# Reordering a four-layer image network's issue: convolution steps, gate products, the last norm's statistics, an inverse transform's input and GpSimd's kernel matrices

### Which function is being tuned?

```python
# layer 0: mixture-of-experts inverted residual block
rw = softmax(relu(mean(x) @ r_w1.T + r_b1) @ r_w2.T + r_b2)
out = silu(_bn(einsum('oc,bchw->bohw', exp_w, x)))         # expansion to 576 planes
kern = einsum('be,eckl->bckl', rw, dw_w)                   # each image's own 5x5 kernels
out = silu(_bn(_dwconv_per_sample(out, kern)))
z = silu(out.mean((2, 3)) @ se_w1.T + se_b1)               # squeeze
sc = sigmoid(z @ se_w2.T + se_b2)                          # gate
out = einsum('boc,bchw->bohw', einsum('be,eoc->boc', rw, pw_w), out * sc[:, :, None, None])
x = x + _bn(out)
# layer 1: local attention over a 7x7 window of v = _gn(x), top 8, layer norm, two products
x = x + L1(_gn(x))
# layer 2 on tokens t: Fourier mixing, then a product pair in fp8 (q8)
X = fft(relu(_bn(_ln_t(t) @ w1.T)), axis=1)
xr = relu(X.real * rd - X.imag * idg + rb); xi = relu(X.imag * rd + X.real * idg + ib)
t = t + _bn(ifft(xr + 1j * xi).real @ w2.T)
t = t + q8_ffn(_ln_t(t), L2_ffn)
# layer 3: linear attention, then a product pair in fp8
t = t + lin_attn(_ln_t(t)); t = t + q8_ffn(_ln_t(t), L3_ffn)
```

### Which lines change?

It keeps every operation and changes where they are issued. On TensorE five of the first ten convolution steps come behind `rest(0)`, the five gate products are spread between the expansions 4 to 7, five steps stand between them and the projection, and the later `conv` calls are renumbered; `mixed` part 0 (the cosine part) is projected after the sine part's inverse transform. VectorE takes `token_stats` of the last norm before the last mixing operation, and the finished image's bias and residual after the group norm. ScalarE empties expansions 4 to 7 in one go before the gate's tanh. GpSimd builds five matrices ahead (`AHEAD`) in place of six.

```diff
-WSLOTS = 6
+WSLOTS, AHEAD = 6, 5
 # sync: the store of the finished image
                         if a:
                             move_rows(2)
-                        if store: (wait ffn1_out; dma_start out <- xw)
                         if a:
                             ...
                             move_sums(0)
                             move_rows(4)
+                        if store: (wait ffn1_out; dma_start out <- xw)
+                        if a:
                             move_sums(1)
 # tensor
+                        conv(5)
+                        rest(0)
                         conv(10)
-                        rest(0)
-                        excite(0)
+                        excite()
                         expand((4,))
-                        excite(1)
-                        expand((5, 6, 7))
+                        gate((0,))
+                        expand((5,))
+                        gate((1,))
+                        expand((6,))
+                        gate((2, 3))
+                        expand((7,))
+                        gate((4,))
+                        conv(15)
                         project(range(0, 2))
-                        conv(16)
+                        conv(20)
                         (gn_group product)
-                        conv(24)
+                        conv(26)
                         (v turned)
-                        conv(35)
+                        conv(37)
                         (xn turned)
-                        conv(37)
+                        conv(39)
                             for t in range(NT):
                                 if t == 2:
-                                    conv(39)
+                                    conv(41)
                                     ...
                                 if t >= 2:
-                                    conv(40 + t * 3 // 2 - 2)
+                                    conv(40 + t * 4 // 3)
...
+                        filter_out(1)
                         expand((0, 1))
                         inverse(1, range(NFT))
-                        inverse(0, (0,))
-                        expand((2, 3))
+                        filter_out(0)
+                        expand((2,))
                         rest(15)
-                        inverse(0, (1, 2))
+                        expand((3,))
+                        inverse(0, (0, 1, 2))
                         rest(16)
 # scalar
-                        keep("E", (4, 5))
+                        keep("E", (4, 5, 6, 7))
                         gate(1)
-                        keep("E", (6, 7))
...
+                        filter_out(1)
                         rest(14)
                         keep("E", (0, 1))
+                        filter_out(0)
                         (odd_k[1])
-                        keep("E", (2, 3))
+                        keep("E", (2,))
                         rest(15)
+                        keep("E", (3,))
 # vector
-                        if store: (y16 + bias; xw += y16), behind scale_projections
+                        if store: (y16 + bias; xw += y16), behind gn_out
...
                                 dve.scalar_tensor_tensor(D, imag, im, P, ALU.mult, ALU.subtract)...
+                                if half_c == 1 and c:
+                                    token_stats("ffn1", PD, st2, mv2)
                                 (spec[:, 4, half_c, :] <- D, Q)
 # gpsimd, matrices of the next image
                                         if b:
-                                            gp.wait_ge(ready["mixed"], at["mixed"] + 4)
+                                            gp.wait_ge(ready["mixed"], at["mixed"] + 3)
+                                    if p == 2 and b:
+                                        gp.wait_ge(ready["sides"], at["sides"] + 3)
...
-                        matrices(range(WSLOTS, 8))
+                        matrices(range(AHEAD, 8))
...
-                        matrices(range(WSLOTS), of_next=True)
+                        matrices(range(AHEAD), of_next=True)
```

More of the change, by code:

```diff
@@ L400, in _ @@
                             move_rows(2)
-                        if store:
-                            sp.wait_ge(ready["ffn1_out"], at["ffn1_out"] + 1)
-                            sp.dma_start(out[bass.ds(i - 3, 1)].rearrange("o c t -> (o c) t"), xw[:]).then_inc(ready["stored"], 16)
                         if a:
@@ L408, in _ @@
                             move_rows(4)
+                        if store:
+                            sp.wait_ge(ready["ffn1_out"], at["ffn1_out"] + 1)
+                            sp.dma_start(out[bass.ds(i - 3, 1)].rearrange("o c t -> (o c) t"), xw[:]).then_inc(ready["stored"], 16)
+                        if a:
                             move_sums(1)
@@ L420, in _ @@
                             if a:
-                                sp.wait_ge(ready["matrices"], at["matrices"] + PAIRS - WSLOTS)
+                                sp.wait_ge(ready["matrices"], at["matrices"] + PAIRS - AHEAD)
                             for s in range(RIN):
@@ L480, in conv @@
                                         pe.wait_ge(ready[f"rows_moved{p // 4}"], at[f"rows_moved{p // 4}"])
[L481 to L484, removed]
+                                    if nth and p < AHEAD:
+                                        pe.wait_ge(ready["first_matrices"], at["first_matrices"] - AHEAD + p + 1)
+                                    if p >= AHEAD:
+                                        pe.wait_ge(ready["matrices"], at["matrices"] + p - AHEAD + 1)
                                     if p % 2 == 0:
@@ L526, in expand, with excite @@
                                 ins.then_inc(ready["expand"], 1)
-                        def excite(k):
-                            if b and k == 0:
+                        def excite():
+                            if b:
                                 pe.wait_ge(ready["dw_out"], at["dw_out"] + 1)
@@ L538, in excite, with gate @@
                                 m.then_inc(ready["se_h"], 1)
-                            elif b:
+                        def gate(ns):
+                            if b:
                                 pe.wait_ge(ready["se_z"], at["se_z"] + 1)
-                                for n in range(NB):
+                                for n in ns:
                                     m = pe.matmul(PB[0:128, 1, n * C:(n + 1) * C], cst["se_w2"][:, n * 128:(n + 1) * 128],
                                                   z[:, 0:1].to_broadcast([RED, C]), start=True, stop=True)
-                                m.then_inc(ready["se_logit"], 1)
+                                if n == NB - 1:
+                                    m.then_inc(ready["se_logit"], 1)
                         def project(rows):
@@ L812, in _, with filter_out @@
                         rest(14)
[L813 to L822, removed]
+                        def filter_out(part):
+                            if not b:
+                                return
+                            pe.wait_ge(ready["mixed"], at["mixed"] + 4 - part)
+                            for k, (k0, fn) in enumerate(FTILES):
+                                for half_c in (0, 1):
+                                    m = pe.matmul(PC[0:fn, part, k * C:(k + 1) * C],
+                                                  spec[:, 4 + part, half_c, k0:k0 + fn], cst["f_w2"][:, half_c, :],
+                                                  start=(half_c == 0), stop=(half_c == 1))
+                            m.then_inc(ready["projected"], 1)
                         def inverse(part, js):
@@ L827, in inverse @@
                                 return
+                            if part == 1:
+                                pe.wait_ge(ready["differences"], at["differences"] + 4)
                             pe.wait_ge(ready["U"], at["U"] + 2 - part)
@@ L1100, in _, with filter_out @@
                             keep("C", (8,))
-                        if b:
-                            for part in (1, 0):
+                        def filter_out(part):
+                            if b:
                                 act.wait_ge(ready["projected"], at["projected"] + 2 - part)
@@ L1243, in rest @@
                                 return
[L1244 to L1250, removed]
+                            if k == 6:
+                                token_stats("la", PD, st2, mv2)
+                                shift_tokens("la", mv2, r2[:], nm2[:])
+                                layer1_out()
+                                scale_tokens("la", xt2, PD, r2[:], nm2[:])
+                            elif k == 14:
+                                shift_tokens("ffn1", mv2, r2[:], nm2[:])
+                                scale_tokens("ffn1", xt2, PD, r2[:], nm2[:], tiles=8)
                             elif k in (2, 3, 4, 16, 17, 18):
@@ L1272, in _ @@
                         scale_projections()
```

(13 more changed lines are left out.)

### What did one profiled run look like?

The page is one execution under the profiler, slowest core; times in us unless marked ns, Lnnn a source line. Parts: engine busy times, 40 slices in busy tenths (PEclk is TensorE's granted clock), DMA queues, the critical chain, the costliest instruction groups (busy, mean ns, idle before and its releaser), DMA issues. The chain is left out here.

```text
span 6596.4 us, 130244 instructions
## 1 busy us (share of the span) xinstructions
PE 6265.0 (95%) x47744; PEld 4326.6 (66%) x47744; DVE 4390.2 (67%) x14119; ACT 3614.3 (55%) x8525; POOL 2423.5 (37%) x2576
## 2 busy tenths in 40 slices
PE   4899999999999999999989999999999999999986
PEld 3666666666666666666666666666666666666664
DVE  1567666676667667667666676676677666666664
ACT  2455555555555555555555555555555555555553
POOL 3333343343343343343333433433433333333420
PEclk9999999999999999999999999999999999999996
DMA  4232332332332332332332332332332332333320
GB/s 100 50 75 60 69 79 60 69 79 60 69 79 60 69 79 60 69 79 60 69 73 55 77 75 56 77 76 55 77 77 54 77 73 58 77 67 63 78 44 6
DMA packets 775593, 443.58 MB, mean 67 GB/s; under 512 B 383985, under 2 KB 762115, under 8 KB 774946
## 3 DMA queue, kind: packets, MB, share of 16 engines
q1 hardware_dynamic: 774946, 435.15, 31.3%
HBM read 23.76 MB, written 19.27 MB: 7 GB/s over the span
## 5 line engine op out<-in xcount | busy, mean ns | idle before, releaser
L1486 POOL TENSOR_TENSOR wmat<-c_diag,kerg 128x320 f32<-128x320 f32 x2304 | 2073.9, 933 | 2643.5 <-issue 1230.4
L491 PE MATMUL PA<-hR,wmat 128*64 128x196 f32 x23040 | 2203.9, 335 | 75.8 <-PEq L1517 59.2
L491 PEld LDWEIGHTS PA<-hR,wmat 128*64 128x64 f32 x23040 | 1539.5, 136 | 696.9 <-issue 426.2
L554 PE MATMUL PB<-accC,wps 128*96 128x448 f32 (+3 forms) x1280 | 477.5, 515 | 16.0 <-DVE wps L1163 16.0
L871 ACT ACTIVATE accR<-PA 128x392 f32<-128x392 f32 x576 | 286.0, 497 | 335.9 <-PE PA L491 326.6
L520 PE MATMUL PA<-xcur,c_exp_w 96*128 96x392 f32 x1024 | 432.2, 538 | 7.6 <-ACT h1p L881 1.3
L881 ACT ACTIVATE h1p<-PA,bn 128x392 f32<-128x392 f32 x512 | 338.4, 677 | 175.6 <-PE PA L520 169.4
L1505 POOL TENSOR_TENSOR v<-enh,x 96x784 f32<-96x784 f32 x64 | 120.1, 1877 | 787.5 <-DVE enh L1380 787.5
L937 ACT ACTIVATE room<-PD 128x784 f16<-128x784 f32 x320 | 262.8, 821 | 256.2 <-PE PD L458 256.2
L1342 DVE TENSOR_TENSOR big<-PC,c_mask 112x308 f32<-112x308 f32 (+2 forms) x448 | 200.4, 447 | 304.2 <-PE PC L699 304.2
L554 PEld LDWEIGHTS PB<-accC,wps 128*96 128x96 f32 (+1 forms) x1280 | 192.0, 165 | 307.0 <-issue 207.9
(11 more groups left out here) (229 smaller groups left out, 11340.7 us busy)
## 6 DMA issues: line engine op xcount, KB each, us to landing
hR<-h1p SPq DMA_DIRECT2D x1024, 106.0 KB, 2.3
hR<-h1p SPq DMA_DIRECT2D x512, 212.0 KB, 4.9
accC<-accR SPq DMA_DIRECT2D x512, 196.0 KB, 3.5
hR<-h1x SPq DMA_DIRECT2D x512, 53.0 KB, 4.5
kerg<-kernp SPq DMA_DIRECT2D x512, 50.0 KB, 2.4
xcur<-in_x SPq DMA_DIRECT2D x64, 294.0 KB, 5.1
out_dram<-xw SPq DMA_DIRECT2D x64, 294.0 KB, 6.3
accC<-accR SPq DMA_DIRECT2D x128, 98.0 KB, 2.6
```

The costliest lines, as they stand in the source:

```text
L491: ins = pe.matmul(PA[64 * t:64 * t + 64, bank("C", q), p % 2 * CW:(p % 2 + 1) * CW], wmat[:, p % WSLOTS, t, dx].rearrange("p c r -> p (c r ...
L554: m = pe.matmul(PB[0:C, r, 0:ACOL[r]], wps[0:kept, n, :], data, start=(n == 0), stop=(n == NB - 1))
L1486: m = gp.tensor_tensor(wmat[:, p % WSLOTS, t], cst["diag"][:].unsqueeze(1).unsqueeze(3).to_broadcast([128, K5, GC, ROUT]), taps.unsqueeze( ...
```

### What were the times without the change?

| what | before |
|---|---|
| median of 3 runs | 6598.64 us (6592.52 to 6611.77) |
| profiled execution, time | 6598.47 us |
| its span | 6596.4 us |
| TensorE busy | 6265.0 us (95%) |
| VectorE busy | 4390.2 us (67%) |
| ScalarE busy | 3614.3 us (55%) |
| GpSimd busy | 2423.5 us (37%) |
| mean granted TensorE clock | 0.982 of 2.4 GHz |
| TensorE busy in the 2000 us from 1000 to 3000 | 1958.93 us |

### Faster or slower?

Run time stayed within half a per cent, up by 0.24%.

| what | before | after |
|---|---|---|
| median | 6599.1 us (6590.55 to 6612.96, 10 runs) | 6616.66 us (6603.85 to 6626.17, 10 runs) |
| ratio to before | | 1.0024, 95% interval 1.0013 to 1.0035 |
| profiled execution, time | 6598.47 us | 6610.78 us |
| its span | 6596.4 us | 6609.0 us |

The account below looks back on a forecast made before the run. TensorE, busy 1958.93 of 2000 us, was taken as the bound; 0.85 us of waits won less 0.35 us of new ones gives 0.5 us a pass, times 63 passes 31 us: 6567 us, range 6535 to 6606 us.

Parts of the forecast that it names:

- forecast gain of 0.5 us a pass: Whole pass: 0.85 us of waits removed less 0.35 us of new waits, 31 us over 63 passes.
- TensorE bounds the kernel: Steady part: TensorE busy 1958.93 of 2000 us; only about 2 us idle a pass and hidden waits can be won.
- The projection's wait for `wps`: Projection on TensorE: five convolution steps now ahead of it remove its wait, 0.25 us a pass.
- Gate products between the expansions fill 0.35 us of hidden waits: Expansions: three take 2.62 us as they wait for ScalarE to empty a bank; gate products between fill about 0.35 us.
- The wait for `xq`: Last fp8 pair: earlier statistics and the turn back one expansion earlier remove its wait, 0.26 us a pass.
- The last products' wait for VectorE's casts: Last products: 40.8 us of waiting stay, since the chain starts when `xq` is there and is not shortened.
- New waits of about 0.35 us a pass from less cover: Behind projection and last similarity: fewer convolution steps left later, new waits estimated at about 0.35 us a pass.
- Chances: Kernel time: faster by over 0.3% 0.62, within 0.3% 0.25, slower by over 0.3% 0.13.
- The strongest rival of the prediction: Group norm, turned rows, attention lose cover: new waits about 1.2 us, about 6620 us; slower by over 0.3% given 0.13.

Follow-up runs that it names:

- the tail's part of the change alone: Kernel before with only cosine projection behind sine inverse, one expansion before turn back, last norm's statistics inside mixing, GpSimd's two waits there: 6585.03 us, ratio 0.9972.

### Why was the prediction wrong: the passes were not shortened, and TensorE's clock drops in more of them?

The measured outcome is 6616.66 against 6599.1 us, 0.24% slower, where 6567 us were forecast. Two things went wrong. The forecast gain of 0.5 us a pass did not come, because the spread gate products cost TensorE as much as the new order of the pass's tail won: an undisturbed pass is as long as before, 98.83 against 98.85 us. And the kernel became slower than before because TensorE's granted clock falls to 1.2 GHz in more passes, and over denser work: the 58 passes in the loop's middle meet 12 drops in place of 8 and lose 31.3 in place of 14.4 us, 16.9 us more, where the medians differ by 17.6 us.

The greater number of drops comes from the spread gate products. With them put back together and the 0.5 us that this saves filled by unread columns of another product, so that the pass is 98.82 us, there are 5 drops, 9.0 us are lost, and the kernel takes 6589.25 us. The higher price of a drop comes with the five convolution steps that now stand right behind the gate.

Step by step, what the prediction said and what was found:

- *TensorE bounds the kernel, and no more than its idle time and hidden waits can be won.* The bound held, but the step took the busy time of the products as fixed. It is not: it depends on their order and on the clock, as the points below show. TensorE's busy time rose from 6265.0 to 6311.7 us with the same 47744 instructions.
- *The projection's wait for `wps`, 0.25 us a pass, goes.* Right: 16.0 us in total became 1.2 us. In the pass with the gate products together, the stretch from expansion 4 to what comes behind fell from 5.06 us, wait included, to 4.69 us.
- *Gate products between the expansions fill 0.35 us of hidden waits.* This step failed, and it lost the forecast gain. The wait went away (with the products together, the last of the three expansions starts 0.61 us after the product before it where the others follow at 0.33 us), but a product of the gate between two expansions takes 0.39 us from start to start where five in a row take 0.26 us each, and an expansion on its own 0.86 us where one of a run takes 0.67 us. The stretch became 5.19 us, against 4.69 us with the products together: 0.5 us lost, the gain from the wait already counted in.
- *The wait for `xq`, 0.26 us a pass, goes.* Right in mechanism (16.9 us became 1.8 us) and too small: the whole tail fell from 14.10 to 13.56 us. Beside the 0.24 us of that wait, the first inverse transform no longer holds a wait for a bank of the expansion (1.82 us for five products before, 1.34 us for four after), and the two filter projections take 2.78 in place of 2.95 us. With the tail's part of the change alone the pass was 98.31 us and the kernel ran 0.28% faster than before.
- *The last products' wait for VectorE's casts stays.* Right: 40.8 and 44.0 us.
- *New waits of about 0.35 us a pass from less cover.* Right in sum, wrong in kind. One wait came, 0.08 us for the turned rows (11 steps take 3.92 in place of 3.84 us), none in the attention. The rest is breaks: each run of convolution steps costs about 0.15 us beside its 0.33 us a step (ten in one run 3.46 us, five and five 3.62 us), and the change has two runs more. Put back alone, the ten-step run gave 0.16 us a pass.
- The sum for an undisturbed pass: -0.54 (tail), -0.37 (expansion and gate stretch by its waits), +0.50 (spread), +0.30 (two more breaks), +0.08 (wait) = -0.03 us. Measured -0.02 us. The forecast was -0.5 us.
- *Chances were worked out with the clock as it was.* This is the step that cost the sign: the forecast had no term for the clock, and it took 16.9 us more than before. Two things were shown to change how many passes meet a drop. The length of the pass: with the new order of the tail alone, TensorE's work around the drop being that of before, 98.31 us a pass met 28 drops, and 98.78 us, padded 9 us behind the projection's start, met 6. The work at the place: in the kernel before padded to 99.17 us there were 14 drops, and 42 when the five gate products had one column in place of 96, with 6626.25 against 6673.18 us. The Trainium skill, "TensorE: Matmul & The Clock Gate", Part 1 (What's actually happening), says that a monitor sets the clock by how busy the array has been, between two levels, and that it is free-running against the kernel. By that rule a drop would need both thin work and its coincidence with the monitor's own rhythm. The traces agree as far as they go: every drop in the middle passes of the kernel before and after begins 95.8 to 98.1 us into the pass, and the rhythm itself was not measured.
- A drop also costs more now. The changed kernel put five dense convolution steps right behind the gate, and at 1.2 GHz they take 3.46 in place of 1.81 us; before, the projection stood there. A drop of 6.8 us cost 3.2 us in place of 2.4 us. Over the middle passes, each us at the low clock cost 0.30 to 0.36 us in the five kernels whose gate and projection stand as before, and 0.45 to 0.57 us in the five with the steps between them. By these figures I estimate the 16.9 us: the low clock lasts 64.9 in place of 41.0 us, which at the old price of 0.35 us is 8.4 us, and the higher price of 0.48 us adds the other 8.5 us.

The strongest rival of the prediction, 6620 us by lost cover of three waiting chains, gave nearly the measured time by another way: those chains lost 0.08 us a pass.

What stays open: no run moved the five dense steps alone, so their share of the excess is an estimate. With the token turn put back behind ten steps the undisturbed pass fell by 0.16 us, but 23 drops came and the kernel took 6632.55 us; whether the turn's place or the new pass length brought them was not separated. The numbers of drops are those of one profiled execution each; the mean granted clock of the other executions goes the same way, for instance 0.968 to 0.970 in all four with thin gate products and 0.980 to 0.982 in all ten of their control.

### What carries over to other kernels?

When an engine is 95% busy, a reordering is paid in breaks as well as in waits: price each new alternation between kinds of products by start-to-start times (here 0.13 to 0.19 us each for float32 products on TensorE) before filling a wait of 0.3 us with it. Where a loop has a thin stretch and the granted clock falls there in some passes, compare the undisturbed pass and the count of drops separately: a pass 0.5 us shorter met 28 drops in place of 8, and unread columns elsewhere, 29 us of work, cost the kernel only 7 us. Products widened by columns that nobody reads may be there for the clock; here, taking them away cost 47 us in all and saved 0.08 us a pass.

### What did the runs show of the hardware beyond that?

VectorE's work became faster where GpSimd was moved away and slower where it was moved to. Bias and residual of the finished image, and the gate's scaling, before the change (timeline of VectorE, and GpSimd's line beside the last two):

```profile
3230.20 1.11 DVE L1163 SCALAR_TENSOR_TENSOR wps<-sg,wpw 128x480 f32<-128x480 f32 x1 [1.50 <-ACT sg L908]
...
3232.51 0.87 DVE L1276 TENSOR_SCALAR y<-y,b2q 96x784 f16<-96x784 f16 x1 [1.20 <-ACT y L985]
3233.42 1.58 DVE L1278 TENSOR_TENSOR xw<-xw,y 96x784 f32<-96x784 f32 x1
...
3231.39 4.37 POOL L1486 TENSOR_TENSOR wmat<-c_diag,kerg 128x320 f32<-128x320 f32 x4 [0.60 <-DVE wps L1163]
```

and after it, with GpSimd's own line and the last mixing operation:

```profile
3216.16 0.57 DVE L1453 SCALAR_TENSOR_TENSOR big<-big 96x393 f32<-96x393 f32 x1
...
3219.43 3.53 POOL L1517 TENSOR_TENSOR wmat<-c_diag,kerg 128x320 f32<-128x320 f32 x4 [18.08 <-issue]
...
3222.28 1.10 DVE L1453 SCALAR_TENSOR_TENSOR big<-big 96x393 f32<-96x393 f32 x1
...
3243.80 0.66 DVE L1185 SCALAR_TENSOR_TENSOR wps<-sg,wpw 128x480 f32<-128x480 f32 x1 [0.27 <-ACT sg L925]
...
3256.36 0.42 DVE L1327 TENSOR_SCALAR y<-y,b2q 96x784 f16<-96x784 f16 x1
...
3256.81 0.97 DVE L1329 TENSOR_TENSOR xw<-xw,y 96x784 f32<-96x784 f32 x1
```

The three lines fell from 1.11, 0.87 and 1.58 us to 0.66, 0.42 and 0.97 us once GpSimd had no matrix in work beside them, while the mixing operation, with GpSimd at its matrices until 3222.96 us, took 1.10 us where the same line took 0.57 us earlier in the pass. The Trainium skill, "SBUF — State Buffer", "SBUF: two separate sides", says that VectorE and GpSimd share one pair of ports, and that for some kinds of VectorE work, among them operations with two SBUF inputs beside a GpSimd operation that reads SBUF, the one that starts first holds the pair for its whole instruction while the other blocks. The durations here agree. It did not move the time: VectorE's busy time fell from 4390.2 to 4336.4 us, and the kernel became slower.
